# Prefetches issued by ScalarE instead of SyncE, and three rearranged steps, in a one-core selective-scan block

## The chip, the core and the metric

One core of a Trainium2 chip runs the whole program. The metric is the device time of one execution in microseconds (us). Engines: PE is TensorE, DVE is VectorE, ACT is ScalarE, POOL is GpSimd, and SP is SyncE, which here only issues DMAs. L421 is line 421 of the kernel before.

## What is computed

Four sequences of 1024 tokens with 256 features pass through one adaptive-layer-norm block. Its first half is a selective state-space layer, its second half a feed-forward layer whose weights are those of one of 8 experts, chosen per sequence by its last token:

```python
sa, ca, ga, sb, cb, gb = modulation(c)             # (4, 256) each; ga, gb kept away from zero
h = layernorm(x) * (1 + ca) + sa
x = x + ga * mamba(h)
h = layernorm(x) * (1 + cb) + sb
x = x + gb * expert_ffn(h)

def mamba(h):                                      # 512 channels, 16 states
    xs, res = split(layer_norm(h, w, b) @ in_proj) # 512 + 512
    xs = silu(causal_conv4(xs))
    dr, B, C = split(xs @ x_proj)                  # 128 + 16 + 16
    delta = softplus(dr @ dt_proj + b)
    # per state n, along the tokens t:
    #   s_n[t] = exp(delta[t] * A[:, n]) * s_n[t-1] + delta[t] * B[t, n] * xs[t]
    y = sum_n s_n[t] * C[t, n] + xs * D
    return (y * silu(res)) @ out_proj + h

def expert_ffn(h):
    e = argmax(gelu(h[last] @ Wp1 + bp1) @ Wp2 + bp2)
    out = (gelu(h @ W1[e] + b1[e]) @ W2[e] + b2[e]) @ Wo + bo
    return h + 0.3 * out
```

## The kernel before

**Tiling.** The 4096 tokens are cut into 8 sections of 512, two for each sequence. Within a section the states are taken one after the other: a *slot* is one state of one section (slot i = 16 S + n, 128 in all). A slot is cut into four *positions*, one for each block of 128 channels, so a section has 64 positions. "Slot 15" below means the last slot of a section, and scan(15,2) its third scan.

**One slot.** POOL makes two products h = du * b (L553, two channel blocks each; `s_dbu` counts them), where `b_bc` holds a row of B that a DMA has spread over all partitions. ACT makes four exps (L669, one for each position, into PSUM banks pA that DVE frees by scanning). DVE makes four scans in place in h (L927), which need exp and product. Of the 512 tokens PE turns three tiles of 128 with matmuls against the identity (L1127), and DVE adds them up with weight C (L937); the fourth tile POOL scales by `c_bc` (L562) and PE adds it up in PSUM (L1135). h has three buffers, so product(i) waits for PE's turns of slot i - 3.

**Fetches of B and C.** Each pair of slots needs one fetch of `b_bc` (L421) and one of `c_bc` (L430), two buffers each. SP issues them at every eighth position (5, 13, 21, 29, ...), after waiting until POOL has used the buffer:

```python
def fetch_b(f):
    i = 2 * f
    if i % NS == 0:
        sp.wait_ge(s_brow, 32 * (i // NS + 1))
    wait(sp, s_dbu, 2 * (i - 2))
    sp.dma_start(b_bc[:, f % 2, :, :], brow_d[...]).then_inc(s_b[f % 2], 16)
```

Here the fetch at an odd slot i waits for product(i,1), so that the next pair can come into the buffer just used.

**The order of the work.** Each engine has one program, in order, written out by hand. All loop over slots and positions; tables say at which position the other steps stand. PRE_POS has the steps that prepare section k while section k - 1 is scanned (negative positions lie one section earlier): layer norm, in_proj, convolution, the projections and at the end, at positions 53 to 56, POOL's four operations delta0, du0, delta1 and du1 (L595, L599), ahead of the products of slots 14 and 15 and of the next section. hxm and hx (L586, L590), also POOL's, make the residual of section k; SP then stores it (L402) and loads the next x (L408). "move" carries the last three columns of the convolution's input over to the next section: zeros for even k (DVE, L1020), a copy by ACT for odd k (L724, 0.19 us each, four times). POST_POS has the steps of the second half of the block, for a *piece* of 256 tokens, two sections or more behind the scan: out_proj (PE, L1333), x1 (DVE, L1032), its statistics, x1_rs (POOL, L618 to L623), xh (ACT, L838), the expert's layers and the store. SP loads a piece's gated y with `load_piece` (L440) after x1 of the piece before. PREP_POS places w_out and w_o, by which POOL scales the output weights of the next sequence (L606, L611), in sections 0, 2, 4 and 6; their inputs come with SP's `load_batch` (four DMAs).

**The last section** (7) has no next section to prepare; it does more pieces of the second half instead, and a tail follows it.

## Time and profile before

| | |
|---|---|
| time, median of 3 runs | 1221.81 us (1221.07 to 1222.82) |
| the profiled execution's own time | 1221.81 us |
| its span, first to last instruction | 1220.0 us |
| mean granted clock of PE | 0.894 |
| first scan of sections 0 to 7, us | 64.4, 203.8, 326.4, 463.0, 596.4, 739.0, 872.7, 1014.0 |
| last scan ends | 1144.8 us |

So there are 64 us of preparation, 1080 us of scans in 8 sections, and 75 us of tail. In the rows below a time is in us from the start of the span, a duration in us unless marked ns; "x4" means four instructions joined into one row. In brackets at the end of a row stands the time that the engine stood idle before the instruction and what ended it. "SPq" is SP's DMA queue: a row gives when the DMA was issued and how long issuing took.

### The profile page before, as it was taken

How to read it: one execution, taken by the hardware profiler on the slowest of the kernel's cores; microseconds unless marked ns; L12 is line 12 of the kernel's file. 1: busy time of each engine (PE TensorE's matmuls, PEld its weight loads, DVE VectorE, ACT ScalarE, POOL GpSimd, SP SyncE). 2: the span in 40 equal slices, each digit the busy share in tenths (PEclk: the TensorE clock that was granted, in tenths of full speed). 3: DMA queues.
4: the chain of work that ended last, by engine and by line, in shares of the span. 5: the costliest groups of instructions: out<-in, count | busy, mean ns of one | idle time of the engine just before them, and what ended most of it. 6: DMA issues, size and time to landing. Idle time of an engine off the chain costs nothing.

```text
span 1220.0 us, 13985 instructions
## 1 busy us (share of the span) xinstructions
PE 928.8 (76%) x4280; PEld 625.9 (51%) x4280; DVE 1033.3 (85%) x1306; ACT 704.1 (58%) x1148; POOL 939.6 (77%) x578
## 2 busy tenths in 40 slices
PE   4857875787577777989697777979687877567788
PEld 1334434543454465655563456645564456456666
DVE  2689988999999989998999889998989879969710
ACT  1525674457555676667645676567755666436352
POOL 5079979997998698897978698896978789758300
PEclk9978986998799899999899898999899898768899
DMA  5112210221033313131133303131132302321010
GB/s 146 33 52 91 78 45 32 89 78 45 25 122 106 103 32 116 51 115 32 44 113 97 111 33 102 55 119 39 44 112 57 121 32 104 120 70 35 1 44 35
DMA packets 64828, 87.79 MB, mean 72 GB/s; under 512 B 15723, under 2 KB 52591, under 8 KB 63727
## 3 DMA queue, kind: packets, MB, share of 16 engines
q1 hardware_dynamic: 61570, 86.89, 22.2%
q8 instruction: 35, 0.57, 0.2%
q10 hardware_dynamic: 3184, 0.02, 0.2%
q14 instruction: 39, 0.31, 0.1%
HBM read 70.80 MB, written 16.09 MB: 71 GB/s over the span
## 4 chain that ended last, share of the span: by engine, by line
PE 34%; DVE 21%; POOL 20%; issue 17%; ACT 7%; DMA 1%; ACTq 1%; DVEq 0%; POOLq 0%; SPq 0%
POOL h L553 9%; DVE h L927 7%; DVE y L937 6%; PE pH L1127 6%; PE pq L1295 4%; PE pp L1213 4%; POOL z L562 4%; PE pp L1231 3%; POOL delta L595 3%; PE pq L1282 2%; DVE hm L973 2%; PE pp L1200 2%; PE pY L1135 2%; PE pA L1282 1%; POOL du L599 1%
## 5 line engine op out<-in xcount | busy, mean ns | idle before, releaser
L553 POOL TENSOR_TENSOR h<-du,b_bc 128x1024 f32<-128x1024 f32 x256 | 604.0, 2372 | 121.9 <-PE pH L1127 79.7
L669 ACT ACTIVATE pA<-delta,A_c 128x512 f32<-128x512 f32 x484 | 332.0, 691 | 275.2 <-DVE h L927 273.4
L1127 PE MATMUL pH<-ident,h 128*128 128x128 f32 x1536 | 257.4, 298 | 115.2 <-DVE y L937 84.0
L927 DVE TENSOR_TENSOR_SCAN h<-pA,carry,h 128x512 f32<-128x512 f32 x244 | 307.1, 1273 | 17.5 <-ACT pA L669 17.3
L927 DVE TENSOR_TENSOR_SCAN h<-pA,h 128x512 f32<-128x512 f32 x240 | 288.3, 1213 | 36.6 <-ACT pA L669 31.8
L937 DVE SCALAR_TENSOR_TENSOR y<-pH,C_t,y 128x512 f32<-128x512 f32 x384 | 280.5, 731 | 32.1 <-PE pH L1127 31.4
L1127 PEld LDWEIGHTS pH<-ident,h 128*128 128x128 f32 x1536 | 197.1, 153 | 195.4 <-DVE y L937 122.4
L562 POOL TENSOR_TENSOR z<-h,c_bc 128x512 f32<-128x512 f32 x128 | 169.0, 1320 | 6.9 <-DVE h L927 6.9
L1200 PE MATMUL pp<-hnT,w_in 128*128 128x512 f32 x248 | 125.0, 602 | 7.2 <-ACT hnT L718 3.7
L1135 PE MATMUL pY<-ident,z 128*128 128x128 f32 x512 | 86.6, 296 | 47.0 <-POOL z L562 46.9
L1213 PE MATMUL pp<-xpre,diag_w 128*128 128x512 f32 x224 | 114.7, 627 | 0.0
L1135 PEld LDWEIGHTS pY<-ident,z 128*128 128x128 f32 x512 | 66.7, 152 | 85.5 <-POOL z L562 62.8
L1231 PE MATMUL pp<-xs,w_x 128*128 128x512 f32 (+1 forms) x120 | 71.0, 736 | 22.3 <-ACT xs L761 22.3
L1295 PE MATMUL pq<-g,w 128*128 128x256 f32 x192 | 58.0, 434 | 2.1 <-ACT g L822 2.1
L1282 PE MATMUL pq<-h2T,w 128*128 128x256 f32 x176 | 48.7, 402 | 10.3 <-issue 6.9
L1333 PE MATMUL pq<-w_out,yg_c 128*128 128x256 f32 x192 | 51.4, 397 | 5.5 <-DVE x L1046 5.5
L1213 PEld LDWEIGHTS pp<-xpre,diag_w 128*128 128x128 f32 x224 | 39.8, 202 | 25.4 <-issue 25.4
L1200 PEld LDWEIGHTS pp<-hnT,w_in 128*128 128x128 f32 x248 | 40.3, 193 | 22.7 <-issue 12.8
L1231 PEld LDWEIGHTS pp<-xs,w_x 128*128 128x128 f32 (+1 forms) x120 | 22.2, 202 | 56.7 <-issue 55.2
L1295 PEld LDWEIGHTS pq<-g,w 128*128 128x128 f32 x192 | 37.9, 215 | 18.2 <-issue 10.8
L1282 PEld LDWEIGHTS pq<-h2T,w 128*128 128x128 f32 x176 | 33.4, 201 | 26.1 <-issue 10.5
L1333 PEld LDWEIGHTS pq<-w_out,yg_c 128*128 128x128 f32 x192 | 36.2, 200 | 19.3 <-issue 16.0
(210 smaller groups left out, 1236.3 us busy)
## 6 DMA issues: line engine op xcount, KB each, us to landing
b_bc<-brow_d SPq DMA_DIRECT2D x64, 512.0 KB, 3.7
c_bc<-crow_d SPq DMA_DIRECT2D x64, 128.0 KB, 4.1
yg_d<-yg_s SPq DMA_DIRECT2D x7, 1024.0 KB, 4.3
yg_c<-yg_d SPq DMA_DIRECT2D x12, 512.0 KB, 5.9
w<-in_L_ffn_W SPq DMA_DIRECT2D x8, 512.0 KB, 3.7
x_t<-in_L_attn_x SPq DMA_DIRECT2D x7, 512.0 KB, 4.1
hx_d<-x_t SPq DMA_DIRECT2D x7, 512.0 KB, 2.9
hx_c<-hx_d SPq DMA_DIRECT2D x12, 256.0 KB, 6.0
```

The lines of the kernel that those rows point to most:

```text
L553: gp.tensor_tensor(h[:, i % HB, two, :], du[:, S % 2, two, :], b_bc[:, i // 2 % 2, i % 2:i % 2 + 1, :].to_broadcast((P, 2, TL)), ALU.mult) ...
L562: gp.tensor_tensor(z[:, j % ZB, :, :], h[:, j % HB, :, LA * P:], c_bc[:, j // 2 % 2, j % 2:j % 2 + 1, :].to_broadcast((P, KI, P)), ALU.mul ...
L669: nc.scalar.activation(exp_place(i, dt), delta[:, S % 2, dt, :], ACT.Exp, scale=A_c[:, dt, n:n + 1]).then_inc(s_dA, 1)
L927: nc.vector.tensor_tensor_scan(h[:, i % HB, dt, :], exp_place(i, dt), h[:, i % HB, dt, :], first, ALU.mult, ALU.add).then_inc(s_scan, 1)
L937: nc.vector.scalar_tensor_tensor(y[:, S % 2, lt, :], pH[(NV * j + lt) % 2][:, :], C_t[:, S % 2, lt, n:n + 1], y[:, S % 2, lt, :], ALU.mult ...
L1127: last = nc.tensor.transpose(pH[(NV * j + lt) % 2][:, dt * P:(dt + 1) * P], h[:, j % HB, dt, lt * P:(lt + 1) * P], ident[:, :])
L1135: last = nc.tensor.matmul(pY[:, dt * P:(dt + 1) * P], z[:, j % ZB, dt, :], ident[:, :], start=False, stop=(j % NS == NS - 1), is_transpose ...
L1200: last = nc.tensor.matmul(bank_of(k, name)[:, :], w_in[:, kd, part + kk * P:part + (kk + 1) * P], hnT[:, kd, :], start=(kd == 0), stop=(kd ...
L1213: last = nc.tensor.matmul(bank_of(k, name)[:, :], diag_w[:, kk, tap, :], xpre[:, kk, tap:tap + TL], start=(tap == 0), stop=(tap == KC - 1))
L1231: last = nc.tensor.matmul(bank_of(k, name)[0:rows, :], w_x[:, kk, cols], xs[:, kk, :], start=(kk == 0), stop=(kk == KI - 1))
L1282: last = nc.tensor.matmul(bk(step[:3])[:, (kk % 2) * CH:(kk % 2 + 1) * CH], w_1[:, kd, kk * P:(kk + 1) * P], w.h2T[:, kd, :], start=(kd == ...
L1295: last = nc.tensor.matmul(bk("down")[:, kd * CH:(kd + 1) * CH], w_2[:, kk, kd * P:(kd + 1) * P], w.g[:, kk, :], start=(kk == 0), stop=(kk ...
```

## The change

Four edits. (1) `fetch_b` and `fetch_c` go from SP's program to ACT's: they stand at p = 1 of each odd slot, behind exp(i,1), with the same waits and the same data; the first three stand behind ACT's steps ahead of the loop. (2) hxm and hx of sections 2 and later go from positions 21 and 25 to 7 and 9. (3) w_out and w_o go from pos2 = 16 and 19 (positions 48 and 51) to 24 and 26 (56 and 58), and the load of their inputs from pos2 = 10 to 20. (4) The copy of "move" goes from ACT to DVE, without its wait for `s_vc`.

```diff
--- before.py
+++ after.py
@@ -31,7 +31,7 @@
 
 
 PRE_POS = dict(
-    ln1=-29, ln1b=-28, ln1_rs=-26, ln2a=-23, ln2b=-23, ln2s=-22, ln2sb=-22, ln2_rs=-19, hn=-6, hnb=-4, hxm=21, hx=25, move=8,
+    ln1=-29, ln1b=-28, ln1_rs=-26, ln2a=-23, ln2b=-23, ln2s=-22, ln2sb=-22, ln2_rs=-19, hn=-6, hnb=-4, hxm=7, hx=9, move=8,
     hnT0=10, hnT0_out=11, hnT1=11, hnT1_out=12,
     in0=12, in0b=13, in0_out=14, in1=14, in1b=15, in1_out=16, in2=16, in2b=17, in2_out=18, in3=18, in3b=19, in3_out=20,
     res0=20, res0b=21, res0_out=22, res1=22, res1b=23, res1_out=24, res2=24, res2b=25, res2_out=26, res3=26, res3b=27,
@@ -60,7 +60,7 @@
 )
 FIRST_POS = dict(PRE_POS, ln1=0, ln1b=1, ln1_rs=3, ln2a=4, ln2b=5, ln2s=6, ln2sb=7, ln2_rs=8, hn=9, hnb=10, hxm=11,
                  hx=13)
-PREP_POS = dict(w_out=16, w_o=19)
+PREP_POS = dict(w_out=24, w_o=26)
 POST_POS = (
     dict(up0=0, up0b=1, up0_out=2, up1=2, up1b=3, up1_out=4, gelu=6, down=8, downa=9, downb=10, downc=11, down_out=12,
          eout=13, eoutb=14, fin=15, oproj=16, oproja=17, oprojb=18, oprojc=19, x1=20, x1_rs=21, xh=24, xhT=25, xhT_out=26,
@@ -412,24 +412,6 @@
                     sp.dma_start(brow_d[k, :, :], bcT[0:NS, :]).then_inc(s_brow, 16)
                     sp.dma_start(crow_d[k, :, :], bcT[NS:2 * NS, LA * P:]).then_inc(s_brow, 16)
 
-            def fetch_b(f):
-
-                i = 2 * f
-                if i % NS == 0:
-                    sp.wait_ge(s_brow, 32 * (i // NS + 1))
-                wait(sp, s_dbu, 2 * (i - 2))
-                sp.dma_start(b_bc[:, f % 2, :, :], brow_d[None, i // NS, i % NS:i % NS + 2, :].to_broadcast((P, 2, TL))
-                              ).then_inc(s_b[f % 2], 16)
-
-            def fetch_c(f):
-
-                i = 2 * f
-                if i % NS == 0:
-                    sp.wait_ge(s_brow, 32 * (i // NS + 1))
-                wait(sp, s_z, i - 2)
-                sp.dma_start(c_bc[:, f % 2, :, :], crow_d[None, i // NS, i % NS:i % NS + 2, :].to_broadcast((P, 2, P))
-                              ).then_inc(s_c[f % 2], 16)
-
             def load_piece(piece):
 
                 b, p = piece
@@ -490,25 +472,16 @@
             for pos in range(64):
                 for step, k in pre_steps(-1, pos):
                     pre(step, k)
-            fetch_b(0)
-            fetch_c(0)
-            fetch_b(1)
             for S in range(NSEC):
                 for pos in range(64):
                     H, pos2 = 2 * S + pos // 32, pos % 32
-                    i = NS * S + pos // KI
-                    if pos % 8 == 5:
-                        if 2 <= (i + 3) // 2 < SLOTS // 2:
-                            fetch_b((i + 3) // 2)
-                        if (i + 1) // 2 < SLOTS // 2:
-                            fetch_c((i + 1) // 2)
                     if pos == 9 and S > 0:
                         store_gated(S - 1)
                     if H >= 4 and pos2 == (11 if H % 4 == 0 else 1):
                         load_piece(B_ORDER[H - 4])
                     if S == NSEC - 1 and pos == 12:
                         load_last()
-                    if H % 4 == 1 and pos2 == 10:
+                    if H % 4 == 1 and pos2 == 20:
                         load_batch(H // 4)
                     if H >= 5 and pos2 == (17, 23)[H % 2]:
                         store(B_ORDER[H - 5])
@@ -657,6 +630,24 @@
             def exp_and_ln():
                 nc.scalar.preload_act_table_set("natural_log_exp_and_others")
 
+            def fetch_b(f):
+
+                i = 2 * f
+                if i % NS == 0:
+                    act.wait_ge(s_brow, 32 * (i // NS + 1))
+                wait(act, s_dbu, 2 * (i - 2))
+                act.dma_start(b_bc[:, f % 2, :, :], brow_d[None, i // NS, i % NS:i % NS + 2, :].to_broadcast((P, 2, TL))
+                              ).then_inc(s_b[f % 2], 16)
+
+            def fetch_c(f):
+
+                i = 2 * f
+                if i % NS == 0:
+                    act.wait_ge(s_brow, 32 * (i // NS + 1))
+                wait(act, s_z, i - 2)
+                act.dma_start(c_bc[:, f % 2, :, :], crow_d[None, i // NS, i % NS:i % NS + 2, :].to_broadcast((P, 2, P))
+                              ).then_inc(s_c[f % 2], 16)
+
             def exp(i, dt):
                 S, n = i // NS, i % NS
                 if n == 0:
@@ -689,6 +680,10 @@
                     if i // NS < NSEC - 1 and at == -1:
                         for e in range(4):
                             exp(i // NS * NS + (AHEAD + e) // KI, (AHEAD + e) % KI)
+                    if p == 1 and i % 2 == 1 and 2 <= (i + 3) // 2 < SLOTS // 2:
+                        fetch_b((i + 3) // 2)
+                    if p == 1 and i % 2 == 1 and (i + 1) // 2 < SLOTS // 2:
+                        fetch_c((i + 1) // 2)
                 if p == 1 and 0 <= i - 1 < SLOTS:
                     keep_last(i - 1)
                 if p == 2 and i >= NS and i % NS == 1:
@@ -717,11 +712,6 @@
                         act.wait_ge(s_scan, 64 * (k - 2) + AHEAD + 4)
                     nc.scalar.activation(hnT[:, kk, :], bank_of(k, b)[:, :], ACT.Identity, scale=nw_c[:, kk:kk + 1],
                                          bias=nb_c[:, kk:kk + 1]).then_inc(s_ppf, 1)
-                if step == "move" and k % 2 == 1:
-                    act.wait_ge(s_pp, filled(k - 1, "conv3" if k > 1 else "conv1"))
-                    if k == 1:
-                        act.wait_ge(s_vc, 2)
-                    nc.scalar.copy(xpre[:, :, 0:KC - 1], xpre[:, :, TL:TL + KC - 1]).then_inc(s_move, 1)
                 if step in ("in0_out", "in1_out", "in2_out", "in3_out"):
                     kk = int(step[2])
                     act.wait_ge(s_pp, filled(k, b))
@@ -872,6 +862,9 @@
             for pos in range(64):
                 for step, k in pre_steps(-1, pos):
                     pre(step, k)
+            fetch_b(0)
+            fetch_c(0)
+            fetch_b(1)
             act.wait_ge(s_Aexp, 2)
             for i in range(SLOTS):
                 for p in range(4):
@@ -1014,10 +1007,14 @@
                         dve.wait_ge(s_xs, 2)
                         nc.vector.tensor_tensor(du[:, 0, two, :], delta[:, 0, two, :], xs[:, two, :], ALU.mult
                                                 ).then_inc(s_du, 1)
-                if step == "move" and k % 2 == 0:
-                    if k > 0:
-                        dve.wait_ge(s_pp, filled(k - 1, "conv3"))
-                    nc.vector.memset(xpre[:, :, 0:KC - 1], 0.0).then_inc(s_move, 1)
+                if step == "move":
+                    if k % 2 == 0:
+                        if k > 0:
+                            dve.wait_ge(s_pp, filled(k - 1, "conv3"))
+                        nc.vector.memset(xpre[:, :, 0:KC - 1], 0.0).then_inc(s_move, 1)
+                    else:
+                        dve.wait_ge(s_pp, filled(k - 1, "conv3" if k > 1 else "conv1"))
+                        nc.vector.tensor_copy(xpre[:, :, 0:KC - 1], xpre[:, :, TL:TL + KC - 1]).then_inc(s_move, 1)
 
             def post(step, piece, tail):
                 if len(piece) == 1:
```

## Rows read from the trace of the kernel before

**Rows 1.** Page of the profile: span, and busy time by engine.
```profile
span 1220.0 us, 13985 instructions
...
PE 928.8 (76%) x4280; PEld 625.9 (51%) x4280; DVE 1033.3 (85%) x1306; ACT 704.1 (58%) x1148; POOL 939.6 (77%) x578
```

**Rows 2.** Waits by line and releaser: us in total, times, longest.
```profile
ACT pA L669 <- DVE h L927: 273.4, 239, 10.6
...
DVE h L927 <- ACT pA L669: 49.1, 55, 2.1
```

**Rows 3.** Waits of SP's DMA queue: us in total, times, longest.
```profile
SPq L421 <- POOL h L553: 457.9, 43, 24.3
```

**Rows 4.** Timeline, section 7, 1054 to 1077 us: start, busy us, instruction, [wait].
```profile
1054.12 0.66 DVE L1032 TENSOR_TENSOR x<-hx_c,pq 128x512 f32<-128x512 f32 x1
...
1066.62 0.32 SPq L421 DMA_DIRECT2D b_bc<-brow_d  x1
...
1067.52 0.53 SPq L440 DMA_DIRECT2D yg_c<-yg_d  x1
...
1073.82 2.04 PE L1333 MATMUL pp<-w_out,delta 128*128 128x256 f32 x4 [10.24 <-DMA yg_c<-yg_d]
...
1076.75 0.75 DVE L937 SCALAR_TENSOR_TENSOR y<-pH,C_t,y 128x512 f32<-128x512 f32 x1 [9.38 <-PE pH L1127]
```

**Rows 5.** Timeline, section 2, slot 15, 456 to 460 us.
```profile
456.97 4.68 POOL L553 TENSOR_TENSOR h<-du,b_bc 128x1024 f32<-128x1024 f32 x2
457.05 1.09 ACT L838 ACTIVATE g<-x,rs_a 128x256 f32<-128x256 f32 x2 [0.90 <-POOL rs_a L623]
...
458.05 1.28 ACT L669 ACTIVATE pA<-delta,A_c 128x512 f32<-128x512 f32 x2
...
459.36 0.32 SPq L421 DMA_DIRECT2D b_bc<-brow_d  x1
...
459.44 1.22 DVE L927 TENSOR_TENSOR_SCAN h<-pA,h 128x512 f32<-128x512 f32 x1 [0.60 <-POOL h L553]
...
459.78 0.38 SPq L430 DMA_DIRECT2D c_bc<-crow_d  x1
```

**Rows 6.** Timeline, section 2, around w_out and w_o, 427 to 440 us.
```profile
427.50 2.36 POOL L606 TENSOR_TENSOR w_out<-w_out,post_row 128x1024 f32<-128x1024 f32 x1
...
435.68 1.28 POOL L611 TENSOR_TENSOR w_o<-w_o,post_row 128x512 f32<-128x512 f32 x1
435.74 0.60 PE L1127 MATMUL pH<-ident,h 128*128 128x128 f32 x4
...
436.91 2.37 POOL L553 TENSOR_TENSOR h<-du,b_bc 128x1024 f32<-128x1024 f32 x1
```

**Rows 7.** Timeline, section 0, slot 5, 116 to 119 us.
```profile
116.84 0.32 SPq L421 DMA_DIRECT2D b_bc<-brow_d  x1
...
117.49 1.22 DVE L927 TENSOR_TENSOR_SCAN h<-pA,h 128x512 f32<-128x512 f32 x1
```

**Rows 8.** Timeline, the start of the loop, 56 to 66 us.
```profile
56.70 0.34 SPq L421 DMA_DIRECT2D b_bc<-brow_d  x1
...
59.05 0.19 ACT L777 COPY C_t<-pH 128x64 f32<-128x64 f32 x1
...
60.85 2.58 POOL L553 TENSOR_TENSOR h<-du,b_bc 128x1024 f32<-128x1024 f32 x1 [30.58 <-DMA b_bc<-brow_d]
...
64.44 1.21 DVE L927 TENSOR_TENSOR_SCAN h<-pA,h 128x512 f32<-128x512 f32 x1
```

**Rows 9.** Timeline of POOL, section 3, 486 to 507 us.
```profile
486.55 2.36 POOL L553 TENSOR_TENSOR h<-du,b_bc 128x1024 f32<-128x1024 f32 x1 [3.82 <-PE pH L1127]
...
504.85 2.35 POOL L586 TENSOR_TENSOR hm<-hm,pre_row 128x1024 f32<-128x1024 f32 x1
```

**Rows 10.** Two lines of DVE: duration ns min/median/max, first and last start us.
```profile
L1020 DVE MEMSET xpre<- x4: 68/68/68, 21.6 to 756.5; 128x12 f32 x4
...
L1054 DVE TENSOR_SCALAR sel<-sel x4: 219/1176/1328, 382.5 to 1165.9; 1x8 f32<-1x8 f32 x4
```

## The prediction, made before the changed kernel was run

> **What bounds the kernel now.** I read the page first, then who waited for whom, then SP's own waits, then the timeline at the places where DVE stood still. DVE is busy for 85% of the span [rows 1]: it carries the scans, and the loop over the 128 slots runs at its pace. So what counts is what DVE waits for. ACT's exps come next: ACT waits 239 times for DVE to free a bank, 273.4 us in all, 1.14 us each [rows 2], so behind most exps ACT has about 1.1 us to spare; yet in 55 cases DVE waits for an exp, 49.1 us [rows 2]. SP stands 457.9 us at its b_bc fetches, waiting for POOL's products [rows 3]. That costs nothing by itself, but SP's queue is in order, and whatever is queued behind such a fetch is late too. Once this reaches the end: in section 7 SP is held until 1066.62 us by the fetch of position 29, and only then issues, at 1067.52, the piece load of position 33. PE needs that load already at position 26, waits 10.24 us for it, and DVE loses 9.38 us [rows 4].
>
> **The change part by part.**
>
> *Fetches off SP.* In section 7 the piece load then waits only for the x1 of the piece before, done at 1054.12 + 0.66 = 1054.78. Issue to PE's start took 1073.82 - 1067.52 = 6.3 us, so the data is there at about 1061.1. PE's wait began at 1073.82 - 10.24 = 1063.58 [rows 4], so it is gone, and DVE's 9.38 us with it. Gain **9.4** (bounds 8.0, if PE then meets a smaller wait, and 10.2, PE's whole wait).
>
> *Fetches on ACT.* 64 pairs of issues, at the odd slots, behind exp(i,1). A pair takes from 459.36 to 459.78 + 0.38, 0.80 us on SP [rows 5]; on ACT I take the same. Where POOL is ahead, the pair lies in the 1.14 us that ACT would otherwise wait [rows 2]: cost nothing; without that cover it would be 0.8 each. But the b fetch of slot i waits for product(i,1), and now everything behind it on ACT waits as well: the copies and activations of that position, then exp(i,2), for which DVE's scan(i,2) waits. At slot 15 POOL is late, because the four delta and du operations are queued ahead of it. In section 2 its product(15,1) ends just before 459.36, when SP's fetch is released, while ACT started exp(15,2) at 458.05, before that [rows 5]. On ACT this order is forbidden: fetch pair 459.36 to 460.16, then the xh activations (1.00 us from 457.05 to the next exp), exp(15,2) 0.7, so scan(15,2) starts at 461.86 at the earliest instead of 459.44: 2.4 us later [rows 5]. DVE does not get this back, for its next work does not wait for POOL. The pattern stands in sections 0 to 6. Sections 0 and 1 have no xh step yet and there scan(15,2) has about 0.2 us more room: 1.2 each. Sum 5 x 2.4 + 2 x 1.2 = **14.4** (bounds: issues free on ACT, 7 x 0.8 less, 8.8; issues twice as dear, 20.0). The same happens at slot 5 of section 0, where POOL also runs late: released 116.84, pair 0.8, exp 0.7, against a scan at 117.49 [rows 7]: **1.0** (0 to 1.8).
>
> *The first fetches.* On SP b_bc is issued at 56.70. On ACT it stands behind ACT's whole head, whose last step, C_t, ends at 59.05 + 0.19 = 59.24: 2.54 us later. The first product then starts at 60.85 + 2.54 = 63.39 and takes 2.36; scan(0,0) starts at about 65.75 instead of 64.44 [rows 5, 8]. **1.3** (0, if later work absorbs it, to 2.5).
>
> *w_out and w_o from positions 48 and 51 to 56 and 58.* They are POOL's, 2.36 and 1.28 us [rows 6], in sections 0, 2, 4, 6. Where they stand now, they partly fill time in which POOL would wait: product(14,0) starts at 436.91, and without them it couldn't start before PE's turn of 435.74 has ended, 436.34 [rows 6]. So taking 3.64 us away ahead of it makes it only 0.57 us earlier, and they return behind du1, ahead of product(15,0) and product(15,1), in a stretch that POOL works through without a gap. product(15,1) ends 3.64 - 0.57 = 3.07 us later, and it releases ACT's fetch and with it DVE. I take this for sections 2, 4 and 6, in section 0 nothing, since there POOL finds its inputs ready earlier: **9.2** (0 if POOL's place is made up elsewhere, to 3 x 3.64 = 10.9). The batch load moves with them, to position 52, behind the store of B and C: its four issues now come later than the waits of that step, but still ahead of POOL's w_out, which has moved as far.
>
> *hxm and hx from positions 21 and 25 to 7 and 9*, sections 1 to 6: 2.35 us each on POOL [rows 9]. In section 3 POOL waits 3.82 us for PE at just that place [rows 9], so 3.8 of 4.7 us fill idle time; the rest delays products that DVE doesn't yet need. Cost nothing; without that cover up to 0.9 x 6 = 5.4. On SP the hx store, the modulation row and the x load come earlier, each queued behind waits that no longer include fetches: nothing waits for them now.
>
> *The move copy from ACT to DVE*, four times. ACT was not short there. On DVE it is a copy of 12 elements. The nearest row below is the memset of the same cells, 0.068 us, the nearest above a tiny single-source operation beside a busy POOL: 0.219 us at its shortest, 1.176 median, 1.328 longest [rows 10]. I take **3.0** for the four (0.3 to 5.3), nearer the upper row, since that one reads SBUF as the copy does.
>
> The spread of that row, 0.219 to 1.328 us for one operation, looks like waiting for POOL. The Trainium skill (SBUF — State Buffer, SBUF: two separate sides) says why it may be: a DVE instruction in a two-port mode and a GpSimd instruction take a shared pair of ports as an exclusive lock, and the loser waits for the whole instruction. What would follow stands under rival E.
>
> *Sum.* - 9.4 + 14.4 + 1.0 + 1.3 + 9.2 + 3.0 = +19.5 us. The profiled execution took 1221.81 us (span 1220.0 [rows 1]), which is also the median: **1241.3 us**, 1.6% slower.
>
> **The rivals.**
> A. *POOL's late operations are absorbed* (the fetch costs 14.4 but w_out and w_o add nothing, because product(14,0) can start earlier than I think): 1241.3 - 9.2 = 1232. For it: in section 0 I expect just that. Against it: POOL has no gap between 436.91 and 459.36 to hide them in.
> B. *Issuing is dearer on ACT than on SP.* If a pair takes 1.6 us instead of 0.8, it no longer fits into 1.14 us [rows 2]: 0.46 us at, say, 35 of the 64 places, 16 us, and 7 x 0.8 = 5.6 more at slot 15: about 1263; half of it 1252. For it: nothing in the loop shows ACT issuing. Against: the SP rows are short.
> C. *Faster.* The place is scan(15,2): if product(15,1) ended some 3 us sooner against ACT's exp(15,1), or if DVE regained the delay in the next section, the 14.4 and the 9.2 would go and the 9.4 stay: 1221.8 - 9.4 + 1.0 + 1.3 = 1214.7 with a free copy, 1217.7 with mine. It decides from the point where slot 15 costs less than 0.6 us a section. For it: the earlier hxm and hx relieve POOL in the middle of each section. Against it: POOL then idles for DVE's statistics ahead of the burst, so that lead is not carried into slot 15.
> D. *Nothing to be seen:* the gain in section 7 is cancelled by a smaller slot 15 (a third of mine, 4.8), and w_out and w_o are absorbed: -9.4 + 4.8 + 1.0 + 1.3 + 3.0 = +0.7, 1222.5. The Trainium skill (DMA: Bandwidth & Descriptors, Issuing engines are not separate DMA queues) has it that issuing from another engine saves only the issuing sequencer's time, usually small beside the transfer; by that alone the move of the fetches would be about neutral. Rows 4 and 5 speak of waits in an in-order queue instead.
>
> E. *The copies on DVE wait out a whole POOL operation each.* POOL is in a product for most of the time, 2.34 us each [rows 5]; four copies that each wait one out take 9.4 us instead of my 3.0: 1247.7. For it: the spread of the tiny operation. Against it: its longest is 1.328, not 2.3 [rows 10]. It is the rule named above, of the Trainium skill (SBUF — State Buffer, SBUF: two separate sides), that gives this case.
>
> **How the numbers follow.** My forecast 0.47, A 0.16, B 0.11, C 0.13, D 0.05, E 0.08. The bound for a visible change is 0.2%, 2.4 us. Faster is C: 0.13; same is D: 0.05; slower is the rest: 0.82. The likeliest case alone runs from 1234 to 1250 (its terms rarely all at one end). The range takes in A, E and the near half of B: 1228 to 1254; C, D and the far end of B are left out, some 0.2.
>
> **What would show it.** In section 7 no DVE wait of 9 us, and the piece load issued at about x1's end. At slot 15 of sections 0 to 6 a DVE wait for ACT of 1 to 6 us ahead of scan(15,2), with ACT idle until POOL's product(15,1) ends and the b_bc issue right behind it; in sections 2, 4, 6 it is some 3 us longer than in 3 and 5, with w_out and w_o between du1 and product(15,1). The first product starts near 63.4 us. DVE's total wait for ACT rises from 49 us to 65 us or more. The copies take 0.2 to 1.3 us. I'd be wrong if ACT's fetch at slot 15 is released before exp(15,1) ends, if POOL waits at w_out for the batch load (then the time is higher), or if ACT's issues take clearly more than 0.4 us each.

## The result, and the profile after

The changed kernel took 1257.74 us (median of 4 runs, 1253.02 to 1258.94) against 1221.88 us before: ratio 1.0291, 95% interval 1.027 to 1.0312. That is 35.9 us slower, where 19.5 had been forecast, and above the range. The page of the profile, as in [rows 1]:

```profile
span 1255.7 us, 13984 instructions
...
PE 942.4 (75%) x4280; PEld 635.4 (51%) x4280; DVE 1040.1 (83%) x1310; ACT 703.3 (56%) x1144; POOL 939.8 (75%) x578
```

The length of each section, from its first scan to the next one's (the last to the end of the scans), in us:

| section | 0 | 1 | 2 | 3 | 4 | 5 | 6 | 7 |
|---|---|---|---|---|---|---|---|---|
| before | 139.4 | 122.5 | 136.6 | 133.4 | 142.5 | 133.7 | 141.3 | 130.8 |
| after | 141.1 | 123.8 | 152.7 | 136.3 | 153.1 | 136.3 | 148.6 | 123.7 |
| difference | +1.7 | +1.2 | +16.0 | +2.8 | +10.6 | +2.6 | +7.3 | -7.1 |

The wait in section 7 is gone; the even sections 2, 4 and 6 lost most. The waits between ACT and DVE (columns as in [rows 2]):

```profile
ACT pA L660 <- DVE h L920: 244.6, 217, 8.8
...
DVE h L920 <- ACT pA L660: 74.3, 67, 4.6
```

DVE's wait for ACT rose from 49.1 to 74.3 us, ACT's spare time behind DVE fell from 273.4 to 244.6. Section 7 of the changed kernel, the place of [rows 4]:

```profile
1097.71 0.66 DVE L1029 TENSOR_TENSOR x<-hx_c,pq 128x512 f32<-128x512 f32 x1
...
1098.40 0.53 SPq L422 DMA_DIRECT2D yg_c<-yg_d  x1
```

The piece load goes out at the end of x1 (1097.71 + 0.66 = 1098.37). The start of the loop, the place of [rows 8]:

```profile
57.91 0.35 ACTq L639 DMA_DIRECT2D b_bc<-brow_d  x1
...
58.86 0.19 ACT L767 COPY C_t<-pH 128x64 f32<-128x64 f32 x1
...
61.80 5.00 POOL L526 TENSOR_TENSOR h<-du,b_bc 128x1024 f32<-128x1024 f32 x2 [31.67 <-DMA b_bc<-brow_d]
```

The first fetch stands behind C_t in ACT's program, but it was issued 0.95 us before C_t ran. So the first product starts at 61.80, not near the 63.4 of the forecast. Section 2, slot 15, the place of [rows 5]:

```profile
473.54 4.64 POOL L526 TENSOR_TENSOR h<-du,b_bc 128x1024 f32<-128x1024 f32 x2
...
475.91 0.33 ACTq L639 DMA_DIRECT2D b_bc<-brow_d  x1
476.33 0.39 ACTq L648 DMA_DIRECT2D c_bc<-crow_d  x1
476.76 0.20 ACT L673 COPY carry<-h 128x4 f32<-128x4 f32 x1 [7.23 <-POOL h L526]
476.86 1.09 ACT L828 ACTIVATE g<-x,rs_a 128x256 f32<-128x256 f32 x2
477.86 1.28 ACT L660 ACTIVATE pA<-delta,A_c 128x512 f32<-128x512 f32 x2
...
478.56 1.22 DVE L920 TENSOR_TENSOR_SCAN h<-pA,h 128x512 f32<-128x512 f32 x1 [4.63 <-ACT pA L660]
```

This is the forecast chain: ACT stands 7.23 us in its own queue until POOL's product(15,1) is done, issues the fetch pair, runs xh, and only then the exp for which DVE waits 4.63 us. New is the move copy. Section 2, positions 7 to 13 (the last row is PE's transpose for the next section):

```profile
343.98 2.38 POOL L526 TENSOR_TENSOR h<-du,b_bc 128x1024 f32<-128x1024 f32 x1
...
345.23 6.96 DVE L1017 COPY xpre<-xpre 128x12 f32<-128x12 f32 x1
346.30 2.36 POOL L563 TENSOR_TENSOR x_t<-x_t,hm 128x1024 f32<-128x1024 f32 x1
348.59 1.28 POOL L535 TENSOR_TENSOR z<-h,c_bc 128x512 f32<-128x512 f32 x1
349.81 2.36 POOL L526 TENSOR_TENSOR h<-du,b_bc 128x1024 f32<-128x1024 f32 x1
352.11 1.21 DVE L920 TENSOR_TENSOR_SCAN h<-pA,h 128x512 f32<-128x512 f32 x1
...
354.66 1.08 PE L1187 MATMUL pp<-ident,hn 128*128 128x128 f32 x4 [9.85 <-issue]
```

A copy of 12 elements lasts 6.96 us: it starts inside one product and ends when the fourth POOL operation in a row ends. A wait inside an instruction shows as busy time, not as a gap: the four copies add 10.3 us to DVE's busy time (which rose by 6.8 in all, as others of DVE's instructions took less). PE does nothing from 346 to 354 us. Two windows of 8 us, from 346 us on (length; busy time of PE, PEld, DVE, ACT, POOL; granted clock; DMA share; GB/s):

```profile
346.00:354.00 8.00, 0.00 (x0) 0.00 (x0) 8.00 (x4) 0.64 (x1) 6.17 (x4) 0.72 0.00 0
354.00:362.00 8.00, 6.38 (x23) 4.90 (x24) 6.35 (x7) 3.66 (x7) 5.26 (x3) 0.50 0.82 273
```

At 0.50 PE runs at 1.2 instead of 2.4 GHz, just when it has to catch up, and DVE waits for it in slots 3 and 4. In the kernel before, 338 to 370 us were granted 1.00. That the copy's wait is what lowered the clock is not shown: with the copy as a reduction (below) PE had work in both windows, and they were granted little too:

```profile
346.00:354.00 8.00, 4.32 (x14) 3.15 (x15) 8.00 (x11) 3.75 (x7) 8.00 (x5) 0.62 0.59 202
354.00:362.00 8.00, 7.56 (x25) 4.28 (x23) 5.71 (x7) 3.82 (x8) 6.95 (x4) 0.74 0.90 288
```

### The profile page after: what moved, and what is told of

Its sections match the earlier page's. It is cut to its first block, busy times and chain, and to the rows that moved or that the text cites. A ratio compares the mean times of both kernels' runs of the same rounds, so it can differ in the third digit from the quotient of the medians.

```text
span 1255.7 us, 13984 instructions
## 1 busy us (share of the span) xinstructions
PE 942.4 (75%) x4280; PEld 635.4 (51%) x4280; DVE 1040.1 (83%) x1310; ACT 703.3 (56%) x1144; POOL 939.8 (75%) x578
## 3 DMA queue, kind: packets, MB, share of 16 engines
q10 hardware_dynamic: 21616, 41.97, 10.3%
## 4 chain that ended last, share of the span: by engine, by line
PE 31%; DVE 22%; POOL 17%; issue 17%; ACT 8%; DMA 3%; ACTq 1%; DVEq 0%; SPq 0%; POOLq 0%
POOL h L526 8%; DVE h L920 7%; DVE y L930 7%; PE pH L1124 5%; PE pq L1292 4%; PE pq L1279 4%; PE pp L1210 3%; DVE hm L966 3%; POOL delta L568 3%; POOL z L535 2%; PE pp L1228 2%; PE pp L1197 2%; ACT pA L660 2%; PE pY L1132 2%; PE pA L1279 1%
## 5 line engine op out<-in xcount | busy, mean ns | idle before, releaser
L660 ACT ACTIVATE pA<-delta,A_c 128x512 f32<-128x512 f32 x484 | 331.1, 691 | 251.5 <-DVE h L920 244.6
L1124 PE MATMUL pH<-ident,h 128*128 128x128 f32 x1536 | 263.1, 303 | 121.2 <-DVE y L930 88.0
L1124 PEld LDWEIGHTS pH<-ident,h 128*128 128x128 f32 x1536 | 201.3, 156 | 204.1 <-DVE y L930 126.7
L1197 PE MATMUL pp<-hnT,w_in 128*128 128x512 f32 x248 | 128.1, 615 | 7.0 <-ACT y L795 3.5
L1132 PEld LDWEIGHTS pY<-ident,z 128*128 128x128 f32 x512 | 70.0, 156 | 78.6 <-POOL z L535 48.4
L1279 PE MATMUL pq<-h2T,w 128*128 128x256 f32 x176 | 55.3, 444 | 10.0 <-issue 6.1
L1279 PEld LDWEIGHTS pq<-h2T,w 128*128 128x128 f32 x176 | 37.1, 224 | 27.2 <-issue 10.1
```

The costliest lines, as they stand in the source:

```text
L660: nc.scalar.activation(exp_place(i, dt), delta[:, S % 2, dt, :], ACT.Exp, scale=A_c[:, dt, n:n + 1]).then_inc(s_dA, 1)
L1124: last = nc.tensor.transpose(pH[(NV * j + lt) % 2][:, dt * P:(dt + 1) * P], h[:, j % HB, dt, lt * P:(lt + 1) * P], ident[:, :])
L1132: last = nc.tensor.matmul(pY[:, dt * P:(dt + 1) * P], z[:, j % ZB, dt, :], ident[:, :], start=False, stop=(j % NS == NS - 1), is_transpose ...
L1197: last = nc.tensor.matmul(bank_of(k, name)[:, :], w_in[:, kd, part + kk * P:part + (kk + 1) * P], hnT[:, kd, :], start=(kd == 0), stop=(kd ...
L1279: last = nc.tensor.matmul(bk(step[:3])[:, (kk % 2) * CH:(kk % 2 + 1) * CH], w_1[:, kd, kk * P:(kk + 1) * P], w.h2T[:, kd, :], start=(kd == ...
```

## The experiments

Differences are medians against the kernel before on the same chip (1222.2 to 1223.1 us). "By slot" compares how long each slot took, from its first scan to the next slot's, in the two profiled executions, so each such figure is from one execution alone.

**The copy as a two-source instruction.** The changed kernel with

```diff
-nc.vector.tensor_copy(xpre[:, :, 0:KC - 1], xpre[:, :, TL:TL + KC - 1])
+nc.vector.tensor_tensor(xpre[:, :, 0:KC - 1], xpre[:, :, TL:TL + KC - 1],
+                        xpre[:, :, TL:TL + KC - 1], ALU.max)
```

> The changed kernel, in which DVE's four move copies are written as tensor_tensor max of the columns with themselves: the same values to the same place by a two-source instruction. Theory T (the copy waits until POOL's running operations give way, which costs 10.3 us in the copies of the changed kernel, 7.0 of them in section 2, and then leaves PE idle, so that its clock falls and DVE waits for it): the four take 0.1 to 0.3 us each, and sections 2, 4 and 6 become 8 to 12, 3 to 6 and 1.5 to 3 us shorter; 1244 us (1241 to 1248). Rival R1 (the copies wait, but the waits of DVE for PE in sections 2 and 4 come from the earlier hxm and hx, which put their transfers ahead of the piece load on SP): only the copies' own 9.6 us go, 1248, and the piece load stays late. Rival R2 (the kind of instruction does not matter: DVE's place in the order does): 1257.

1255.14 us (ratio 1.027, 1.025 to 1.029). A miss: the four copies took 0.15, 6.98, 1.58 and 1.58 us, as the plain copies did. Either the place decides, or this kind of instruction waits too.

**The copy as a reduction.**

```diff
-nc.vector.tensor_copy(xpre[:, :, 0:KC - 1], xpre[:, :, TL:TL + KC - 1])
+nc.vector.tensor_reduce(xpre[:, :, 0:KC - 1], xpre[:, :, TL:TL + KC - 1].unsqueeze(3), AX_X, ALU.max)
```

> The changed kernel with DVE's four move copies written as a tensor_reduce over one element each: the same values, one source, in the same place of DVE's program. In the traces so far reductions on DVE take 0.15 us beside a busy POOL, while plain copies and the max of two sources wait. T (it is the kind of instruction that waits for POOL): 0.15 us for each of the four, no wait, and the time of the kernel with ACT's copy, 1248.6 (1246 to 1251). R2 (it is the place in DVE's order; any instruction there waits): four copies as in the changed kernel, 7.0, 1.6 and 1.6 us, and 1255 to 1258.

1246.81 us (1.0206, 1.0182 to 1.023), as expected. That is 24.62 us above the kernel before, where the changed kernel is 35.86 above: 11.2 us less. The copy's line in the three kernels (plain copy, max, reduction; duration ns min/median/max, first and last start):

```profile
L1017 DVE COPY xpre<-xpre x4: 149/1576/6965, 93.8 to 926.2; 128x12 f32<-128x12 f32 x4
```
```profile
L1017 DVE TENSOR_TENSOR xpre<-xpre x4: 149/1581/6977, 94.5 to 924.9; 128x12 f32<-128x12 f32 x4
```
```profile
L1017 DVE TENSOR_REDUCE xpre<-xpre x4: 141/156/157, 94.7 to 918.2; 128x12 f32<-128x12 f32 x4
```

And the reduction in section 2, with POOL's product around it:

```profile
344.86 2.35 POOL L526 TENSOR_TENSOR h<-du,b_bc 128x1024 f32<-128x1024 f32 x1
...
346.09 0.16 DVE L1017 TENSOR_REDUCE xpre<-xpre 128x12 f32<-128x12 f32 x1
```

Same place, same busy POOL, same values: 0.16 us. So it is the kind of instruction. The Trainium skill (SBUF — State Buffer, Who interferes with whom) has it so: copies can, and instructions with two SBUF inputs do, contend with GpSimd for a shared port pair, tensor_reduce on trn2 never does. The runs agree for all three. The same section lets the loser wait for a whole instruction of the other; here it waited for the rest of one and three more, and the measurement decides. Not every POOL operation holds the copy up: the first of the four ran in 0.15 us inside one of 128x4 elements that lasted 1.01 us.

Slots 3 and 4 of section 2, behind the copy, lost 4.3 us with the reduction and 4.8 with the plain copy. So PE's low clock there explains little of what the copies cost: their own time on DVE, 10.3 us against 0.6, comes near the 11.2.

**The copy back on ACT.**

```diff
+if step == "move" and k % 2 == 1:                # in ACT's program, as before; DVE's copy goes
+    ...                                          # with its waits
+    nc.scalar.copy(xpre[:, :, 0:KC - 1], xpre[:, :, TL:TL + KC - 1]).then_inc(s_move, 1)
```

> The changed kernel with the move copy of odd sections back on ACT, as before the change. T: as with max, 1244 us (1241 to 1248), since what cost time was the wait of DVE, not its 0.1 us of work; ACT's copy takes 0.19 us. R1: 1248. If ACT has become short by the fetches, it comes out above the max kernel by more than 2 us.

1248.61 us (1.022, 1.0201 to 1.0239), near the kernel with reductions; R1's figure. The copies took 0.19 us each. In section 2 PE still waited 3.75 us for the piece, so a part was hx's, and slot 4 lost 5.96.

**hxm and hx back.**

```diff
-hxm=7, hx=9
+hxm=21, hx=25
```

> The changed kernel with hxm and hx back at positions 21 and 25; the copies stay on DVE as plain copies. T: the run of POOL operations that the copy of section 2 waited out (product, hx, scale, product) has a gap again, and the piece load is no longer behind the hx transfers: the copies take 0.1 to 2.4 us each, the sum of the four below 6 instead of 10.3; 1247 us (1243 to 1252). R1: the waits of DVE for PE in sections 2 and 4 go, but the copy of section 2 stays near 7 us: 1251. If hxm and hx cost nothing where they went, as I had forecast: 1257.

1249.15 us (1.0229, 1.021 to 1.0249), as expected. The copies took 0.15, 2.38, 1.43 and 1.42 us: without hx in the run of POOL operations the longest is one product.

**One edit at a time, on the kernel before.** First the copy:

```diff
-nc.scalar.copy(xpre[:, :, 0:KC - 1], xpre[:, :, TL:TL + KC - 1]).then_inc(s_move, 1)          # ACT
+nc.vector.tensor_copy(xpre[:, :, 0:KC - 1], xpre[:, :, TL:TL + KC - 1]).then_inc(s_move, 1)   # DVE
```

> The kernel before with one edit: the four move copies on DVE as plain copies. T: they meet POOL's products, but no hxm and hx beside them: 0.1 to 2.4 us each, 3 to 7 us in all, 1226 us (1223 to 1231). My forecast's term: 3.0, 1224.8. If a copy on DVE costs what it did in the changed kernel wherever POOL is busy: 10 us and what follows, 1235.

1232.21 us, 9.9 more (1.0099, 1.0072 to 1.0126), runs from 1228.43 to 1236.83, so just above the range. In the profiled execution, the fastest of them, with a span 6.6 us longer than before, the copies took 0.15, 1.26, 2.57 and 0.47 us. The 2.57 is the rest of a scale and the whole product behind it: without hx, too, a copy can wait for more than one operation. What made the slower three slower is not known.

The fetches, as in the changed kernel:

```diff
+if p == 1 and i % 2 == 1 and 2 <= (i + 3) // 2 < SLOTS // 2:
+    fetch_b((i + 3) // 2)                        # in ACT's program, no longer in SP's
+if p == 1 and i % 2 == 1 and (i + 1) // 2 < SLOTS // 2:
+    fetch_c((i + 1) // 2)
```

> The kernel before with one edit: the fetches of B and C on ACT. My forecast's terms: -9.4 in section 7, 14.4 at slot 15, 1.0 and 1.3 at the start: +7.3, 1229.4 us (1224 to 1236), with a DVE wait of 1.2 us (sections 0 and 1) and 2.3 us (2 to 6) ahead of scan(15,2). Rival (an issue on ACT is dearer than on SP, so that exps are late at many of the 64 places): 1240 or more, with DVE's waits for ACT up by 15 us and more outside slot 15.

1236.85 us, 14.7 more (1.013, 1.0113 to 1.0147): twice my terms, above the range and below the rival's. By slot, slot 15 of sections 0 to 6 lost 1.30, 0.94, 2.55, 2.40, 2.60, 2.39 and 2.58, in all 14.8; slot 6 of section 7 gained 9.49. The rest of the profiled execution's +13.5 us is 8.3: 0.8 ahead of the first scan, and, where I had put nothing, 3.1 at slot 0 of sections 3 to 6, 1.4 at slots 11 and 12 of section 1, 1.1 at slot 9 of section 7, where ACT's fetch waits for POOL once more, 1.0 at slots 3 and 4 of section 0, which two kernels with the fetches on SP (the piece load ahead of the hx store, and the first of the better versions) lose as well, and smaller pieces. At slot 0 DVE waits 0.31 to 0.42 us for PE in each of the four sections, and 0.25 to 0.27 for an exp in three of them; before, it had one wait there, of 0.13.

w_out and w_o:

```diff
-PREP_POS = dict(w_out=16, w_o=19)
+PREP_POS = dict(w_out=24, w_o=26)
-if H % 4 == 1 and pos2 == 10:
+if H % 4 == 1 and pos2 == 20:
     load_batch(H // 4)
```

> The kernel before with one edit: w_out, w_o and the batch load later. My forecast's term was 9.2 with ACT's fetch behind product(15,1). In the changed kernel the wait at slot 15 is 4.6 us in sections 2, 4 and 6 and 2.3 in 3 and 5, which makes the term 2.3 x 3 = 6.9; with the fetch on SP, scan(15,2) still waits for product(15,1) itself: 1228 us (1225 to 1231). Rival (a later product costs only where ACT's queue waits for it, and DVE makes good the 0.6 us that it waits now): no change, 1222.

1231.84 us, 9.7 more (1.0083, 1.0067 to 1.01), just above the range. By slot, slots 14 and 15 of sections 2, 4 and 6 lost 3.06, 3.08 and 3.51. But there is no fetch on ACT here. Section 2, slot 15:

```profile
457.94 1.27 POOL L611 TENSOR_TENSOR w_o<-w_o,post_row 128x512 f32<-128x512 f32 x1
...
460.25 0.20 POOL L623 TENSOR_TENSOR rs_a<-rs_a 128x2 f32<-128x2 f32 x1
460.40 4.65 POOL L553 TENSOR_TENSOR h<-du,b_bc 128x1024 f32<-128x1024 f32 x2
460.48 1.09 ACT L838 ACTIVATE g<-x,rs_a 128x256 f32<-128x256 f32 x2 [3.98 <-POOL rs_a L623]
461.48 1.28 ACT L669 ACTIVATE pA<-delta,A_c 128x512 f32<-128x512 f32 x2
...
462.85 1.22 DVE L927 TENSOR_TENSOR_SCAN h<-pA,h 128x512 f32<-128x512 f32 x1 [2.05 <-ACT pA L669]
```

POOL's four small operations for xh stand behind w_o too, ACT's xh waits 3.98 us for them, and exp(15,2) stands behind xh: POOL's lateness reaches DVE without any fetch.

hxm and hx:

```diff
-hxm=21, hx=25
+hxm=7, hx=9
```

> The kernel before with one edit: hxm and hx at positions 7 and 9. With the copy back on ACT the changed kernel still lost some 6 us in section 2, 3 in section 4 and 1 to 2 in 1 and 6 beyond slot 15. R1, now part of the theory (hx's store, the modulation row and the x load come ahead of the piece load in SP's queue, and the x load waits for the store to land; PE then waits for the piece): the piece load of section 2 is issued some 6 us after the store of the gated y instead of 4, and PE waits up to 4 us: 1232 us (1227 to 1236). My forecast: 0 (up to 5.4). Rival (these losses come with the fetches on ACT, not with hx): 1222.

1220.0 us over 10 runs (0.9982, 0.9968 to 0.9997), 2.2 less. A miss: I had expected 1232. By slot, in an execution of 1221.58 us, slot 4 of section 2 lost 6.45 us, and sections 4 and 6 gained 2.0 and 2.8. So the loss that I expected is there, and gains that I had not expected make up for it. Section 2:

```profile
346.75 0.38 SPq L402 DMA_DIRECT2D hx_d<-x_t  x1
...
351.69 0.38 SPq L408 DMA_DIRECT2D x_t<-in_L_attn_x  x1
...
352.12 0.62 SPq L440 DMA_DIRECT2D yg_c<-yg_d  x1
...
357.49 2.04 PE L1333 MATMUL pq<-w_out,yg_c 128*128 128x256 f32 x4 [3.74 <-DMA yg_c<-yg_d]
...
361.28 0.75 DVE L937 SCALAR_TENSOR_TENSOR y<-pH,C_t,y 128x512 f32<-128x512 f32 x1 [4.55 <-PE pH L1127]
```

SP's x load waits until the hx store has landed, the piece load stands behind it (352.12 instead of 348.90 us before), PE waits for the piece and DVE for PE.

**The piece load ahead of the hx store.** The kernel with only hxm and hx early, and

```diff
-if H >= 4 and pos2 == (11 if H % 4 == 0 else 1):
+if H >= 4 and pos2 == (9 if H % 4 == 0 else 1):     # position 9, ahead of hx
     load_piece(B_ORDER[H - 4])
```

> The kernel with only hxm and hx early, with SP's piece load of the even sections moved from position 11 to 9, ahead of the hx store. T (what was lost in section 2, 6.45 us in slot 4, is the piece load behind the x load, which waits for the hx store to land): the piece load of section 2 goes out at 348.9 us again, PE's wait of 3.7 us goes, section 2 is no longer than before, and the gains of sections 4 to 6 stay: 1213.5 us (1211 to 1216.5). Rival (the loss in section 2 is chance of PE's clock, and slot 4 would vary from run to run): 1220.

1214.85 us (0.9933, 0.9915 to 0.9951). Section 2 again:

```profile
349.83 0.62 SPq L440 DMA_DIRECT2D yg_c<-yg_d  x1
350.50 0.60 SPq L442 DMA_DIRECT2D hx_c<-hx_d  x1
351.15 0.46 SPq L402 DMA_DIRECT2D hx_d<-x_t  x1
```

PE has no wait for the piece, and slot 4 loses nothing.

**Section 7 without moving a fetch.** The kernel before with

```diff
+if S == NSEC - 1 and pos == 28:
+    load_piece(B_ORDER[-5])          # and not at position 33
```

> The kernel before with one edit: in section 7 SP issues the piece load of position 33 already at position 28, ahead of the fetch of position 29; every fetch stays on SP. If the wait in section 7 is SP's order alone, the load goes out at about x1's end (1054.8 us), DVE's wait of 9.4 us goes and nothing else changes: 1213 us (1211.5 to 1215). With the fetches on ACT section 7 became 7.8 us shorter, of which 9.5 in slot 6 and 1.1 lost again in slot 9. Rival (PE then waits for another input there, or DVE loses it again in the slots behind): 1216 or more.

1213.06 us (0.9917, 0.9897 to 0.9936). Slot 6 gains the same 9.49 us, and no other slot changes by more than 1.5.

**The fetches on ACT, two positions later.** The kernel with only the fetches on ACT, and

```diff
-if p == 1 and i % 2 == 1 and (i + 1) // 2 < SLOTS // 2:
+if p == 3 and i % 2 == 1 and (i + 1) // 2 < SLOTS // 2:
     fetch_c((i + 1) // 2)            # fetch_b alike
```

> The kernel with only the fetches on ACT, but two positions later in each odd slot, behind exp(i,3) instead of exp(i,1): the same 64 pairs on the same engine with the same waits. T (the cost is what stands behind the fetch that waits for product(i,1): exp(15,2)): product(15,1) is done when ACT comes to the fetch, scan(15,2) waits as in the kernel before, and the 14.8 us that slot 15 gave in the seven sections go; section 7 keeps its 7.8 us: 1222 us (1218 to 1226). Rival (64 pairs of issues take ACT's time): the loss moves to other slots, 1232 or more.

1211.05 us (0.9918, 0.9891 to 0.9945; runs from 1207.26 to 1215.61, the fastest of them profiled), 12.1 below the kernel before, so 26.8 better than with the fetches two positions earlier, and lower than I had expected. Section 2, slot 15:

```profile
457.31 1.29 ACT L660 ACTIVATE pA<-delta,A_c 128x512 f32<-128x512 f32 x2
458.62 0.33 ACTq L639 DMA_DIRECT2D b_bc<-brow_d  x1
458.70 1.22 DVE L925 TENSOR_TENSOR_SCAN h<-pA,h 128x512 f32<-128x512 f32 x1 [0.56 <-ACT pA L660]
```

The exps come first, the fetch afterwards, and DVE's wait is about as long as in [rows 5] (0.56 against 0.60 us); slot 15 changes by 0.04 us at most in all sections. The 64 pairs of issues on ACT cost next to nothing by this time. The Trainium skill (DMA: Bandwidth & Descriptors, Issuing engines are not separate DMA queues) has the time of issuing usually small beside the transfer, and this run agrees. What costs is a wait in an in-order program with an exp behind it.

**Two edits together.** The first is the kernel with reductions, with hxm and hx back; the second the kernel with only the fetches on ACT, with hxm and hx early:

```diff
-hxm=7, hx=9
+hxm=21, hx=25
```
```diff
-hxm=21, hx=25
+hxm=7, hx=9
```

> The changed kernel with hxm and hx back at 21 and 25 and the copies as one-element reductions, which wait for nothing: so only the fetches on ACT and the later w_out and w_o are left. If the four edits add up, it comes out at 1222.2 + 14.7 + 9.6 = 1246.5 us (1243.5 to 1249). Rival (the excess of 3.4 us over the sum of the single edits is these two together, at slot 15, where both make scan(15,2) wait): 1249.5 or more. If it is below 1243.5, hxm and hx, which alone gained 2.2, lose when the fetches are on ACT.

> The kernel before with two edits: the fetches on ACT behind exp(i,1), and hxm and hx early. If they add up: 1222.2 + 14.7 - 2.2 = 1234.7 us (1232 to 1237.5). Rival (with ACT's fetch at slots 1 and 3 behind the products, and the hx store and x load around the piece load, PE stalls longer in sections 2 and 4): 1238 or more.

The first: 1245.16 us (1.0189, 1.0166 to 1.0212), 22.2 more; these two add up within what the medians leave open (14.7 + 9.7 = 24.4). The second: 1238.34 us (1.0131, 1.0114 to 1.0148), 15.3 more, where 14.7 - 2.2 = 12.5 would be the sum; so the early hxm and hx, alone a gain of 2.2, cost 0.7 beside the fetches, a difference that intervals of some 2 us on either side do not tell from nothing.

Four of the kernels differ only in the copies and in hx. All have the fetches on ACT and w_out and w_o late (us above the kernel before):

| | hxm and hx late | hxm and hx early |
|---|---|---|
| copies as reductions | 22.17 | 24.62 |
| plain copies | 26.82 | 35.86 |

So plain copies cost 4.6 us with hx late and 11.2 with hx early, and the early hx costs 2.4 beside reductions and 9.0 beside plain copies. Each of the four is known to some 2 to 3 us. Their profiled executions say the same: slots 2 to 4 of section 2 lost 0.8, 4.4, 2.9 and 11.7 us (the upper line first).

**Better versions.** The kernel before with hxm and hx early and both edits of the piece load:

```diff
-hxm=21, hx=25
+hxm=7, hx=9
+if S == NSEC - 1 and pos == 28:
+    load_piece(B_ORDER[-5])
-if H >= 4 and pos2 == (11 if H % 4 == 0 else 1):
+if H >= 4 and H < 2 * NSEC - 1 and pos2 == (9 if H % 4 == 0 else 1):
     load_piece(B_ORDER[H - 4])
```

> The kernel before with hxm and hx early, the piece load of the even sections ahead of the hx store, and in section 7 the piece load at position 28. If the two gains stand in different places they add up: 1221.9 - 8.4 - 9 = 1204.5 us (1202 to 1208). Rival (DVE is then bound by POOL or ACT elsewhere and one gain eats the other): 1211 to 1214.

1205.81 us (0.9861, 0.9844 to 0.9879): the two gains add up. And the same without section 7's edit, with the fetches on ACT behind exp(i,3):

```diff
+if p == 3 and i % 2 == 1 and 2 <= (i + 3) // 2 < SLOTS // 2:
+    fetch_b((i + 3) // 2)
+if p == 3 and i % 2 == 1 and (i + 1) // 2 < SLOTS // 2:
+    fetch_c((i + 1) // 2)
```

> The kernel before with the fetches on ACT behind exp(i,3), hxm and hx early, and the piece load of the even sections ahead of the hx store; w_out, w_o and the copy stay as they were. T: the gains of the two kernels add up: 1211.05 - 8.3 = 1203 us (1200 to 1207), with nothing left to do in section 7. Rival (the gain that the fetches gave beyond section 7 and that of hxm and hx are the same waits in sections 4 and 6): 1206 to 1209.

1208.16 us (0.9874, 0.9847 to 0.99), runs from 1205.06 to 1212.9: in the rival's range and above mine. That does not decide for the rival, for in the profiled one, at 1212.9, SP issued the piece load of section 2 late, at 351.76 us, 5.9 after the store of the gated y (4.3 in the kernel before), and PE waited 3.85 us for the piece after all (slot 4: +6.7 us).

## Why the prediction was wrong

The direction and the places at slot 15 and in section 7 were right; the sum was 16.4 us short. By slot, in the changed kernel, slot 15 of sections 0 to 6 lost 24.0 us in all (14.4 + 9.2 = 23.6 forecast) and slot 6 of section 7 gained 9.5. What was not forecast stands in slots 2 to 4 of sections 2, 4 and 6, 17.3 us, where I had put the 3.0 of the copies, and at slot 0 of sections 3 to 7, 5.0 us, where I had put nothing.

| step | forecast | measured |
|---|---|---|
| section 7's wait goes | -9.4 | -9.5 in slot 6 |
| fetch behind product(15,1) | 14.4 | 14.8 |
| slot 5 of section 0 [rows 7] | 1.0 | 1.0 in the changed kernel; 0.0 with the fetches alone, where slots 3 and 4 had just lost 1.0 |
| the first fetches | 1.3 | first scan at 64.61 instead of 64.44 [rows 8]: 0.2; 0.8 with the fetches alone |
| w_out and w_o | 9.2 | 9.7 alone |
| fetches elsewhere | 0 | 14.7 + 9.5 - 14.8 - 0.8 = 8.6 with the fetches alone |
| move copies | 3.0 | 9.9 alone, 11.2 beside the other three edits |
| hxm and hx | 0 | -2.2 alone, 0.7 beside the fetches, 9.0 beside the other three edits |

The kernel before has a row that bears on the copies and that the prediction did not use. It is an instruction of DVE with 8 elements and two inputs, a few steps behind the one of [rows 10], that lasts nearly as long as POOL's product beside it, three times out of four:

```profile
387.02 2.33 POOL L553 TENSOR_TENSOR h<-du,b_bc 128x1024 f32<-128x1024 f32 x1
387.11 2.26 DVE L1066 SCALAR_TENSOR_TENSOR sel<-iota,sel 1x8 f32<-1x8 f32 x1
```

- *The step that failed most is "I take 3.0 for the four (0.3 to 5.3)".* I had used the longest of four rows, 1.328 us [rows 10], as an upper end. A wait for POOL has no such end: it depends on how many POOL operations stand back to back at that place. Rival E (9.4) named the mechanism; I gave it 0.08 because the row that I read did not reach 2.3 us. The row shown here reaches it. In section 2 even E was an understatement, since there the early hx closed the gap between product and scale. E's sum comes near the measured one by luck: no copy took E's 2.34 us, the four took 0.15, 6.96, 1.58 and 1.58.
- *"Where POOL is ahead ... cost nothing".* ACT's 1.14 us [rows 2] is a mean. The fetches alone cost 14.7, my terms for them made 7.3. Slot 9 of section 7, slots 11 and 12 of section 1 and slot 0 of sections 3 to 6 are further places where DVE loses time; that my search for late products stopped at slots 15 and 5 was the mistake. Rival B's reason, dearer issues, fell with the fetches at exp(i,3). The 3.1 us at slot 0 are only in part the waits for PE and for exps shown above, and their origin is open: with the fetch two positions later 2.3 us remain there in sections 3 to 5.
- *"Cost nothing" and "nothing waits for them now", of hxm and hx.* SP's queue had fewer waits, but the x load waits for the hx store, and the piece load stands behind both. And on POOL the two lengthen the run of operations that the copy waits out. I had priced the two edits one by one; together they cost some 5 to 7 us more than apart (the four kernels above: 35.86 - 26.82 - 24.62 + 22.17 = 6.6, and 5.3 in slots 2 to 4 of section 2).
- *"On ACT it stands behind ACT's whole head", of the first fetch.* It was issued at 57.91 us, ahead of C_t and not behind it at 59.24, and the first scan had 1.0 us to spare behind the first product (60.85 + 2.58 against 64.44 [rows 8]). So the 1.3 was too much.
- *w_out and w_o.* The size came out, and 3.07 a section was exact for two of three; that it works through the fetch on ACT was only one of two ways. Without the fetch it comes through xh, so that the 9.7 measured alone agree with 9.2 is in part luck.
- The sum of the four single edits is 9.9 + 14.7 + 9.7 - 2.2 = 32.1 against 35.9. The 3.8 us between them are no more than the medians leave open, and edits that cost more or less in company partly cancel in it: the copies took 9.9 us alone, 4.6 beside the fetches and the late w_out and w_o, and 11.2 with the early hx as well.

Still open: why the fetches at exp(i,3) gain some 2 us in each of sections 4 and 6 beside section 7, what lowered PE's clock in section 2, and why a copy gets in behind one POOL operation in sections 4 and 6 and behind the fourth in section 2.

## What to carry to other kernels

A wait that moves to a compute engine holds everything behind it there: issue a prefetch from such an engine only where its condition is already met, some positions later than the buffer comes free. In an in-order DMA queue, ask of each issue what it waits for and who stands behind it; here putting one load ahead of the issue that held it gained 9 to 10 us (section 7) and made another move worth 8 (hx). A tiny copy on DVE beside a busy POOL is priced by POOL's queue, not by its size; a reduction of one element on DVE (0.16 us) or a copy on ACT (0.19 us) did not wait.

## What the hardware showed that was not expected

- A one-element reduction as a copy took 0.14 to 0.16 us where copy and max took up to 6.98.
- The copy lost to four POOL operations in a row, 343.98 to 352.17 us. POOL's times show no wait for it.
- PE's granted clock fell to 0.50 in section 2 of the changed kernel after 8 us in which PE did nothing. In section 1, from 222 to 234 us, it stayed at 1.00, while with the copy on ACT it was 0.61 and then 0.53 there, with slot 3 2.2 us longer, though PE had been busy as long in the 6 us before (3.9 and 3.8 us). What made the difference is open.
- An issue on ACT's queue went out 0.95 us before the copy that stands ahead of it in ACT's program had run (57.91 against 58.86 us).
